# First gates staged by VectorE, the second router moved up, the last experts in quarters

## The diff under test

The gates and ups of items 0 and 1 are copied from their banks to SBUF by VectorE, and the Silus of both come after the last exponential of the cross-attention. ScalarE makes the high parts of the first three items, not GpSimd. Gate and up of item 2 are issued ahead of down of item 0, and two residuals follow that down. The second router starts one item earlier; its exponential is a power of e on GpSimd (`half[:, 4:5]` holds e), and its comparisons are divided over two items. The last two experts of the second half are worked on in quarters of 256 tokens, both experts for tokens 512 to 767 and then for 768 to 1023. The accumulators of the second half lie in a bank per tile, and two of its four last norms are on ScalarE (`fnmr` is minus the mean times rstd).

```diff
@@ -267,17 +268,33 @@
         def expert(ei):
             return NE if ei == 0 else ei - 1
 
+        NI, STAGED, BY_ACT = 2 * NE + 4, 2, (4, 5)
+
         def order(i):
-            return expert(i % (NE + 1)), i // (NE + 1)
+
+            if i <= NE:
+                return i, 0, 512
+            if i < 2 * NE:
+                return i - (NE + 1), 512, 512
+            return NE - 1 + i % 2, 512 + 256 * ((i - 2 * NE) // 2), 256
+
+        def routing(i):
+
+            ei, t0, nt = order(i)
+            j = ei - 1 + NE * (t0 // 512)
+            return j, slice(t0 % 512, t0 % 512 + nt)
 
         def wait_wb(eng, i):
 
-            j = i - 1 - i // (NE + 1)
+            j, _ = routing(i)
             eng.wait_ge(f_wb[j % NW], 16 * (j // NW + 1))
 
-        NI = 2 * (NE + 1)
         GATE, UP, RB = 2, 3, (1, 0)
-        ACC = (5, 6, 7, 4)
+        ACC = ((5, 0), (5, D), (6, 0), (6, D), (7, 0), (1, 0), (4, 0), (0, 0))
+
+        def acc(t):
+            return bank[:, ACC[t][0], ACC[t][1]:ACC[t][1] + D]
+
         HIGH, LOW = (0, 3), (2, 1)
         S2_HEAD = (2, 0, 3, 1)
 
...
@@ -498,15 +514,19 @@
             all_steps(a_step, x_early, x_step, x_first)
             def token_rstd(t):
                 pool.wait_ge(f_var, done(t))
-                rstd_of(fmv[:, t, 1:2], 1, frstd[:, t:t + 1]).then_inc(f_rstd, 1)
-
-            high_part_of(0)
+                if t in BY_ACT:
+                    link(rstd_of(fmv[:, t, 1:2], 1, frstd[:, t:t + 1]))
+                    g.tensor_scalar(fnmr[:, t:t + 1], fmv[:, t, 0:1], half[:, 3:4], frstd[:, t:t + 1], ALU.mult, ALU.mult).then_inc(f_rstd, 1)
+                else:
+                    rstd_of(fmv[:, t, 1:2], 1, frstd[:, t:t + 1]).then_inc(f_rstd, 1)
+
             norm_factors(6)
-            high_part_of(1)
-            high_part_of(2)
+            normalised(6)
             norm_factors(7)
-            normalised(6)
             normalised(7)
+            pool.wait_ge(f_lsub, done(1))
+            g.tensor_tensor(ex[:].rearrange("p t e -> p (t e)"), half[:, 4:5].to_broadcast((P, HT * NE)),
+                            lg[:].rearrange("p t e -> p (t e)"), ALU.pow).then_inc(f_exp, 1)
             for t in range(NPAIR):
                 token_rstd(t)
 
...
@@ -618,9 +638,15 @@
                 sc.wait_ge(ld_ctx, 16 * 4)
 
             def silu_of(i):
-                sc.wait_ge(f_g, done(i))
+                nt = order(i)[2]
+                if i < STAGED:
+                    sc.wait_ge(f_pg, done(i))
+                    g = sl[:, i % 2]
+                else:
+                    sc.wait_ge(f_g, done(i))
+                    g = bank[:, GATE, 0:nt]
                 wait_free(sc, f_act, i, 2)
-                a.activation(sl[:, i % 2], bank[:, GATE, :], ACT.Silu).then_inc(f_silu, 1)
+                a.activation(sl[:, i % 2, 0:nt], g, ACT.Silu).then_inc(f_silu, 1)
 
             def logits_rows(hf):
                 sc.wait_ge(f_lt, done(hf))
...
@@ -639,40 +665,47 @@
             def high_part_of(i):
                 sc.wait_ge(f_act, done(i))
                 wait_free(sc, f_dn, i, 3)
-                a.copy(act_r(i, 0), act[:, i % 2]).then_inc(f_ahi, 1)
+                nt = order(i)[2]
+                a.copy(act_r(i, 0)[:, 0:nt], act[:, i % 2, 0:nt]).then_inc(f_ahi, 1)
 
             def fill(m, t):
                 if (m, t) == (B - 1, 2):
                     logits_rows(0)
                 if (m, t) == (B - 1, 6):
                     exponents(0)
-                if (m, t) == (B, 0):
-                    silu_of(0)
                 if (m, t) == (B, 5):
                     weight_rows(0)
 
             all_steps(a_step, x_early, x_step, x_first)
             transposed_values(6, 4)
             gathered_values(B - 1)
+            silu_of(0)
             silu_of(1)
             scaled(5)
+            high_part_of(0)
+            silu_of(2)
             h_high(5, 4)
+            high_part_of(1)
             transposed_values(7, 7)
+            high_part_of(2)
             scaled(6)
-            silu_of(2)
+            silu_of(3)
             h_high(6, 4)
-            silu_of(3)
             scaled(7)
             high_part_of(3)
+            silu_of(4)
             h_high(7, 4)
-            for i in range(4, NI):
+            high_part_of(4)
+            for i in range(5, NI):
                 silu_of(i)
                 high_part_of(i)
-                if i == 6:
+                if i == 5:
                     logits_rows(1)
-                    exponents(1)
-                if i == 9:
+                if i == 7:
                     weight_rows(1)
+            for t in BY_ACT:
+                sc.wait_ge(f_rstd, done(t))
+                a.activation(fy[:, t], acc(t), ACT.Identity, bias=fnmr[:, t:t + 1], scale=frstd[:, t:t + 1]).then_inc(f_oa, 1)
 
 
         @block.vector
...
@@ -793,24 +826,38 @@
                 ve.wait_ge(bo_mm, 1)
                 v.tensor_tensor(xb[:, 4:5], xb[:, 4:5], bank[:, 6, 0:1], ALU.add).then_inc(bo_ready, 1)
 
+            def staged_gate(i):
+
+                ve.wait_ge(f_g, done(i))
+                v.tensor_copy(sl[:, i], bank[:, GATE, :]).then_inc(f_pg, 1)
+
+            def staged_up(i):
+
+                ve.wait_ge(f_u, done(i))
+                v.tensor_copy(act[:, i], bank[:, UP, :]).then_inc(f_pu, 1)
+
             def product(i):
 
+                ei, _, nt = order(i)
+                gs, u = sl[:, i % 2, 0:nt], act[:, i % 2, 0:nt]
                 ve.wait_ge(f_silu, done(i))
-                if order(i)[0] != NE:
+                if ei:
+                    j, tok = routing(i)
                     wait_wb(ve, i)
-                    v.tensor_tensor(sl[:, i % 2], sl[:, i % 2], wb[:, (i - 1 - i // (NE + 1)) % NW], ALU.mult).then_inc(f_sw, 1)
-                    ve.wait_ge(f_sw, i - i // (NE + 1))
-                ve.wait_ge(f_u, done(i))
+                    v.tensor_tensor(gs, gs, wb[:, j % NW, tok], ALU.mult).then_inc(f_sw, 1)
+                    ve.wait_ge(f_sw, i - i // (NE + 1) if i < 2 * NE else i - 1)
+                if i < STAGED:
+                    ve.wait_ge(f_pu, done(i))
+                else:
+                    ve.wait_ge(f_u, done(i))
+                    u = bank[:, UP, 0:nt]
                 wait_free(ve, f_alo, i, 2)
-                v.tensor_tensor(act[:, i % 2], bank[:, UP, :], sl[:, i % 2], ALU.mult).then_inc(f_act, 1)
+                v.tensor_tensor(act[:, i % 2, 0:nt], u, gs, ALU.mult).then_inc(f_act, 1)
 
             def low_part_of(i):
+                nt = order(i)[2]
                 ve.wait_ge(f_ahi, done(i))
-                v.tensor_tensor(act_r(i, 1), act[:, i % 2], act_r(i, 0).bitcast(F32), ALU.subtract).then_inc(f_alo, 1)
-
-            def item(i):
-                product(i)
-                low_part_of(i)
+                v.tensor_tensor(act_r(i, 1)[:, 0:nt], act[:, i % 2, 0:nt], act_r(i, 0)[:, 0:nt].bitcast(F32), ALU.subtract).then_inc(f_alo, 1)
 
             def logits_less_maximum(hf):
                 ve.wait_ge(f_lg, done(hf))
...
@@ -819,15 +866,21 @@
                 v.tensor_tensor(lg[:], lps, lmax[:].rearrange("p (t o) -> p t o", o=1).to_broadcast((P, HT, NE)),
                                 ALU.subtract).then_inc(f_lsub, 1)
 
-            def two_largest(hf):
+            def compared(hf, first, end):
                 ve.wait_ge(f_lsub, done(hf))
-                for e in range(NE):
+                for e in range(first, end):
                     if e > 0:
                         v.tensor_tensor(ahead[:, :, e, 0:e], lg[:, :, 0:e], lg[:, :, e:e + 1].to_broadcast((P, HT, e)), ALU.is_ge)
                     last = v.tensor_tensor(ahead[:, :, e, e:NE], lg[:, :, e:NE], lg[:, :, e:e + 1].to_broadcast((P, HT, NE - e)),
                                            ALU.is_gt)
-                link(last)
-                link(v.tensor_reduce(rank[:], ahead[:], AX.X, ALU.add))
+                last.then_inc(f_cmp, 1)
+
+            def ranks(hf):
+                ve.wait_ge(f_cmp, (1, 3)[hf])
+                v.tensor_reduce(rank[:], ahead[:], AX.X, ALU.add).then_inc(f_rank, 1)
+
+            def selected_weights(hf):
+                ve.wait_ge(f_rank, done(hf))
                 ve.wait_ge(f_exp, done(hf))
                 link(v.scalar_tensor_tensor(wsel[:], rank[:], 2.0, ex[:], ALU.is_lt, ALU.mult))
                 link(v.tensor_reduce(wsum[:], wsel[:], AX.X, ALU.add))
...
@@ -836,53 +889,71 @@
                                 ALU.mult).then_inc(f_w, 1)
 
             def token_statistics(t):
-                hf = t // HT
-                if t % HT < 2:
-                    ve.wait_ge(f_sum, done(hf))
+                if t < 2:
+                    ve.wait_ge(f_sum, done(0))
+                elif t < HT:
+                    ve.wait_ge(f_dn, done(NE))
+                elif t % 2 == 0:
+                    ve.wait_ge(f_sum, done((t - 2) // 2))
                 else:
-                    ve.wait_ge(f_dn, done((NE + 1) * hf + NE))
```

(122 more changed lines are left out.)

## The program it belongs to

```python
x = _layernorm(x + attn(x))                  # 16 heads of 16, over 64 tokens
x = _layernorm(x + xattn(x, ctx_2048))       # channels are the 64 tokens, 8 heads of 8, softmax over 256
h = _rmsnorm(x, rms_weight)
probs = jax.nn.softmax(h @ router_w)         # 8 experts
topv, topi = jax.lax.top_k(probs, 2)
topv = topv / jnp.sum(topv)                  # put into w_dense (tokens x experts)
g = jnp.einsum('td,edf->tef', h, w_gate)     # f = 128
u = jnp.einsum('td,edf->tef', h, w_up)
eo = jnp.einsum('tef,efd->ted', silu(g) * u, w_down)
moe = jnp.einsum('te,ted->td', w_dense, eo)
sh = silu(h @ sw_gate) * (h @ sw_up) @ sw_down
x = _layernorm(x + moe + sh)
```

## Baseline

| | |
|---|---|
| median of 3 runs | 317.9 us (317.65 to 318.07) |
| the profiled execution, its own time | 317.73 us |
| its span | 315.9 us |
| PE busy | 286.0 us, 91% |
| PE weight load busy | 191.4 us, 61% |
| DVE busy | 205.4 us, 65% |
| ACT busy | 152.9 us, 48% |
| POOL busy | 124.9 us, 40% |
| mean granted clock of TensorE | 0.96 |
| chain that ended last | PE 69%, DVE 10%, POOL 8%, issue 6%, ACT 3%, DMA 2% |

### One profiled run, no edit

The page is one execution under the profiler, slowest core; times in us unless marked ns, Lnnn a source line. Parts: engine busy times, 40 slices in busy tenths (PEclk is TensorE's granted clock), DMA queues, the critical chain, the costliest instruction groups (busy, mean ns, idle before and its releaser), DMA issues.

```text
span 315.9 us, 6178 instructions
## 1 busy us (share of the span) xinstructions
PE 286.0 (91%) x2246; PEld 191.4 (61%) x2246; DVE 205.4 (65%) x443; ACT 152.9 (48%) x321; POOL 124.9 (40%) x206
## 2 busy tenths in 40 slices
PE   2997989988599999999999999997899889999991
PEld 1445867764265555555555455553578678888891
DVE  6427767856667788887979897541375573367535
ACT  1116845550145767676767777675533263133220
POOL 7067258742492939374747221300445000011003
PEclk9999999997759999999999999996999999999999
DMA  7928600244031232232322300000412100413101
GB/s 220 368 52 255 218 2 1 106 150 116 2 133 52 101 87 103 84 120 68 114 75 101 86 2 4 3 2 0 135 47 56 35 0 0 145 63 96 35 0 66
DMA packets 19665, 26.09 MB, mean 83 GB/s; under 512 B 3284, under 2 KB 13956, under 8 KB 19636
## 3 DMA queue, kind: packets, MB, share of 16 engines
q1 hardware_dynamic: 19636, 25.71, 25.7%
HBM read 20.11 MB, written 5.42 MB: 81 GB/s over the span
## 4 chain that ended last, share of the span: by engine, by line
PE 69%; DVE 10%; POOL 8%; issue 6%; ACT 3%; DMA 2%; SPq 0%; POOLq 0%; DVEq 0%; ACTq 0%
PE bank L1139 8%; PE bank L1201 8%; PE bank L1149 7%; PE bank L985 7%; PE bank L1075 6%; PE bank L897 5%; PE bank L1001 4%; DVE b_nmax L749 4%; PE bank L1085 4%; PE bank L912 3%; PE bank L922 2%; POOL b_w_lo L484 2%; PE bank L962 2%; PE bank L937 2%; PE bank L948 2%
## 5 line engine op out<-in xcount | busy, mean ns | idle before, releaser
L749 DVE TENSOR_REDUCE b_nmax<-bank 128x2 f32<-128x512 f32 x128 | 83.1, 686 | 22.3 <-PE bank L1075 22.1
L573 ACT ACTIVATE b_px<-bank 128x512 f32<-128x512 f32 x128 | 75.0, 599 | 44.4 <-PE bank L1085 43.9
L1075 PE MATMUL bank<-b_kmx,b_qs 64*128 64x512 f32 x128 | 53.8, 496 | 4.1 <-DVE b_nmax L749 2.2
L1085 PE MATMUL bank<-b_qs,b_kmx 64*128 64x256 f32 x256 | 54.0, 330 | 2.9 <-ACT b_px L573 2.4
L985 PE MATMUL bank<-b_px,b_vst 128*32 128x256 f32 x512 | 42.2, 402 | 0.0
L1075 PEld LDWEIGHTS bank<-b_kmx,b_qs 64*128 64x128 f32 x128 | 24.1, 195 | 25.9 <-DVE b_nmax L749 15.1
L1085 PEld LDWEIGHTS bank<-b_qs,b_kmx 64*128 64x128 f32 x256 | 35.1, 193 | 6.5 <-ACT b_px L573 3.4
L406 POOL TENSOR_TENSOR b_xst<-b_mv,b_half 128x1 f32<-128x1 f32 x16 | 3.4, 213 | 64.2 <-DVE b_mv L694 64.2
L1201 PE MATMUL bank<-b_w_hi,b_kmx 128*128 128x256 f32 x144 | 27.1, 287 | 0.9 <-DVE b_kmx L809 0.9
L406 POOL TENSOR_TENSOR b_frstd<-b_fmv,b_half 128x1 f32<-128x1 f32 x8 | 1.5, 191 | 65.2 <-DVE b_fmv L845 65.2
L430 POOL TENSOR_TENSOR b_roped<-b_rope 128x256 f32<-128x256 f32 x16 | 11.7, 729 | 33.6 <-DVE b_rope L738 33.6
(11 more groups left out here) (130 smaller groups left out, 537.1 us busy)
## 6 DMA issues: line engine op xcount, KB each, us to landing
xscr<-b_hilo SPq DMA_DIRECT2D x8, 512.0 KB, 2.8
b_cx<-wrows SPq DMA_DIRECT2D x16, 256.0 KB, 3.4
b_qs<-xscr SPq DMA_DIRECT2D x24, 128.0 KB, 2.7
b_kmx<-xscr SPq DMA_DIRECT2D x48, 64.0 KB, 2.5
w_raw<-in_wgu SPq DMA_DIRECT2D x9, 256.0 KB, 4.2
w_raw<-in_wdn SPq DMA_DIRECT2D x9, 128.0 KB, 4.4
a_xT<-in_xT SPq DMA_DIRECT2D x2, 512.0 KB, 5.9
b_x<-in_x SPq DMA_DIRECT2D x1, 1024.0 KB, 11.3
```

The costliest lines, as they stand in the source:

```text
L573: a.activation(px[:, tb // 4, S2_HEAD[tb % 4]].rearrange("p c q -> p (c q)"), bank[:, 5 + tb % 2, :], ACT.Exp, scale=float(XD) ** -0.5).th ...
L749: v.tensor_reduce(nmax[:, (k + 1) % 2, c, 2 * hp + gr::4], bank[:, 2 + t % 2, :].rearrange("p (h k) -> p h k", h=2), AX.X, ALU.max, negate ...
L1075: mm(bank[:, 2 + t % 2, :], qs[r, b % NSLOT, gr, P * c:P * c + P], kmx[r, b % NSLOT, gr].rearrange("p e k -> p (e k)"), start=True, stop=T ...
L1085: last = mm(bank[:, 5 + tb % 2, D * c:D * c + D], kmx[r, s, gr, j % 2, P * c:P * c + P], qs[r, s, gr, :], start=True, stop=True, skip_grou ...
```

## Measured

New time over old: 0.9704, so faster.

The changed kernel takes 308.42 us (median of 4 runs, 307.74 to 309.11) where the kernel before takes 317.77 us (317.64 to 318.07): a ratio of 0.9704, 95% interval 0.9678 to 0.9731, or 9.35 us less. The profiled execution took 307.74 us, its span is 305.8 us.

What follows compares the result with a forecast made beforehand. TensorE was taken to set the time, so only holes, clock and tail could pay: 5.4 + 0.7 + 1.8 + 2.1 = 10.0 us, less 0.9 us for new waits, gives 317.9 - 9.1 = 308.8 us, range 306.8 to 312.2.

Steps and rivals of the forecast that it cites:

- The first hole: At the first Silu between two exponentials: TensorE's 2.44 us idle should go; with the half clock behind it, 5.4 us.
- its clock: Behind TensorE's idle time at the first Silu: work at half clock, 3.4 us less 0.6 us idle, about 3 us saved.
- the second hole: At the second router, TensorE idle 1.97 us: GpSimd's power without table loads and comparisons over two items save 1.8 us.
- The term for the first downs: Between 225 and 230 us, 0.88 us idle: third gate and up cover the wait before the first down, saving 0.7 us.
- The tail term: After the last matmul, 4.5 us: with quarters only one tile's statistics, rstd and norm (about 2.3 us) remain, saving 2.1 us.
- The allowance: 0.9 us set against the gains for new waits: less cover between up and down in quarters, ScalarE and VectorE exchanging first items.

## Looking back

### Why the prediction was right, and where its steps were wrong

The prediction was 308.8 us, and 308.42 us was measured. It said that the change removes idle times of TensorE ("holes") and shortens the end. The first hole is 2.44 us behind the first Silu, with half clock after it; the second is 1.97 us at the second router; 0.88 us of idle time lie about the first down; and the end is the time after the last matmul. The direction, the first hole and its clock were right. The reason given for the second hole was wrong, and the other terms were mis-sized in ways that cancel, so that it came within 0.4 us is in part luck.

**The main cause is the Silu that stood between two exponentials, through TensorE's idle time and the half clock behind it.** With that Silu alone put back into the changed kernel, TensorE again waits 2.5 us for the next exponential and then runs at half clock (1.2 instead of 2.4 GHz) for so long that 3.4 us of clock are lost. The stretch from the first router's logits to the last matmul grows from 97.52 to 103.26 us. The timed runs give 4.0 us for the same edit, 312.83 us on a chip where the kernel before took 318.62.

**That the idle time lowers the clock, as the prediction assumed, is shown.** Ten matmuls of no use put into the hole of the kernel before kept the clock at 1.00 and took it from 318.62 to 315.78 us, with both table loads still there and the exponential as late. By the Trainium skill, page "TensorE: Matmul & The Clock Gate", section "Part 1: The HAM clock gate (the "warmup" mystery)", half rate is the default and "activity releases the throttle". The traces agree: in these runs the clock fell only in or behind idle time of TensorE.

**The first hole with its clock was put at 2.4 + 3 = 5.4 us, and the traces of before and after differ by 5.92 us there.** The part from the first router's logits to the output projection of the seventh pair took 23.91 us in the kernel before, 20.98 us with the hole filled by matmuls, and 17.99 us in the changed kernel. So the lost clock was worth 2.93 us, as predicted, but not for the reason given: the prediction took 0.6 us of idle time off the 3.4 us, while the clock fell only 0.1 us before TensorE resumed. Instead 3.4 us of lost clock cost 2.93 us of time (and 1.7 us cost 1.5 us in the traces below); why not all of it, no row shows. The hole was the term that was too small, 2.99 us instead of 2.4; for the 0.5 us beyond its idle time no row of idle time stands.

**What the prediction did not see is that this cost is drawn anew in each execution.** The same hole of 2.4 us lost 3.4 us of clock in two traces and 1.7 us in three, among them variants that have the instructions of the kernel before up to the hole; these three took 22.44 to 22.46 us for the part that took 23.91 us. The second hole, 1.97 us, lost nothing in the kernel before and 1.7 us in the variant with the end alone changed. Twenty timed executions of the kernel before on one chip ran from 316.3 us, at the highest mean granted clock (0.965), to 319.7 us, at 0.945. This fits that the gain of the timed medians, 9.35 us, is smaller than that between the two traces from the first router's logits on, 10.98 us; there a further 0.9 us was lost ahead of any change, to a longer stretch of half clock between the attentions. The page says in the same section that the monitor runs free of the kernel, so that the point of transition varies. The traces agree: the clock fell 0.1 us before TensorE resumed (at 215.58) in the kernel before, and 1.5 us after it (at 215.31) in the kernel with the second router alone changed. Here is the busy time by stretch, first of the kernel before, then of the other; the granted clock stands third from the end:

```profile
215.00:216.00 1.00, 0.42 (x2) 0.43 (x2) 0.00 (x0) 1.00 (x3) 0.00 (x0) 0.75 0.00 0
216.00:217.00 1.00, 1.00 (x10) 0.27 (x9) 0.00 (x0) 0.88 (x2) 0.00 (x0) 0.50 0.00 0
```

```profile
215.00:216.00 1.00, 0.69 (x10) 0.45 (x10) 0.00 (x0) 1.00 (x4) 0.00 (x0) 1.00 0.00 0
216.00:217.00 1.00, 1.00 (x13) 0.43 (x6) 0.22 (x1) 0.51 (x2) 0.00 (x0) 0.89 0.00 0
```

**Wrong was the reason for the second hole.** The prediction said that GpSimd's power in place of the exponential with its two table loads, and the divided comparisons, would remove it. The kernel before shows the wait and what ScalarE does around it:

```profile
252.98 0.57 ACT L627 COPY b_xw<-bank 8x512 f32<-8x512 f32 x1
253.57 1.28 ACT L631 ACT_TABLE_LOAD   x1
253.61 0.41 PE L1186 MATMUL bank<-b_con,b_xw 8*128 8x8 f32 x4 [1.97 <-ACT b_xw L627]
...
255.11 1.28 ACT L623 ACT_TABLE_LOAD   x1
```

TensorE waits for the copy of the logits, which stands behind item 6 in ScalarE's order, and resumes before either load has ended. With that copy alone moved one item ahead, loads and comparisons kept, the hole is gone and the kernel takes 315.62 us where it took 318.47; with the whole router changed it takes 315.81 where it took 318.62. From the second router's logits to the last matmul the copy alone saves 2.02 us and the whole router 2.03 us. The size, 1.8 us, was nearly right, since it was read off the idle time; power and divided comparisons brought nothing that can be measured in the kernel before. Whether the changed kernel needs them was not tested.

**The term for the first downs was too small.** The prediction counted 0.7 us for the third gate and up ahead of the first down. Between the output projection and the second router's logits the traces show 1.61 us less at equal work: 0.88 + 0.27 us of idle time between 225 and 235 us, and 0.46 us for which no row of idle time stands. With the Silu put back into the changed kernel, none of this returned, so it does not hang on the Silu. That it comes from the new order of the first items is what is left; which move brings it was not tested.

**The tail term was too large.** The prediction had 2.1 us (its own figures, 4.5 less 2.3, give 2.2). From the last matmul to the last norm 4.48 us became 2.93, 1.55 less, and the end alone, changed in the kernel before, shows 2.94 us. The prediction took the chain of one tile for the tail. But the rstds of the last four tiles stand one behind the other on GpSimd, and the last one starts 0.7 us after its statistics. Taking the statistics of two of them ahead shortened the tail to 2.61 us, at the price of a wait of 1.0 us at the last down.

**The allowance was too large.** 0.9 us was set aside for new waits; in the changed kernel's trace TensorE waits for nothing after 195 us, and the quarters alone cost about 0.25 us. Together: 10.0 - 0.9 = 9.1 us was forecast. The two traces differ by 0.5 us more at the first hole, 0.9 at the first downs, 0.2 at the router and 0.65 of unused allowance, and by 0.55 less at the tail, which makes 10.8 of the 10.98 us. That the timed medians show 9.35 us is this larger gain less the chance of the clock, ahead of the change and behind the first hole; how much of it is which, the timed runs do not tell.

### What to carry to other kernels

When an engine's function tables alternate inside a pipeline, look at what the reload delays: here two loads and a Silu, 3.2 us of ScalarE's row, left TensorE idle for 2.4 us, and together with the half clock putting that Silu back made 5.7 us in the traces. Count a hole of 2 us in a dense stretch of matmuls with the clock behind it, as a range (0 to 2.9 us of time here), and where the work cannot be moved, matmuls of no use in the hole can already pay. And read a hole by the instruction that ends it, in the order of the engine that was late: the table loads beside the wait for the second router's logits were innocent, one copy one item too late was the cause.

### What was not expected of the hardware

A power on GpSimd over 32 elements per partition took 5.43 us, where one over a single element takes 0.55 us and the exponential by ScalarE 0.23 us beside its two loads:

```profile
247.93 5.43 POOL L528 TENSOR_TENSOR b_ex<-b_half,b_lg 128x32 f32<-128x32 f32 x1 [12.17 <-DVE b_lg L866]
```

It did no harm here: in the same trace TensorE has no wait after 195 us.

A change of table cost ScalarE only the load. The first Silu of the kernel before ends at 213.62, the load runs from 213.63 for 1.28 us, and the exponential starts at 214.93:

```profile
213.02 0.60 ACT L623 ACTIVATE b_hilo<-bank 128x512 f32<-128x512 f32 x1
213.63 1.28 ACT L573 ACT_TABLE_LOAD   x1
214.93 0.60 ACT L573 ACTIVATE b_px<-bank 128x512 f32<-128x512 f32 x1
```

The Trainium skill, page "ScalarE: Activation LUTs", section "What ACT_TABLE_LOAD costs", has the same 1283 ns for the load, but adds a drain of about 1380 ns for every switch; no such time stands in this trace, and the measurement decides.
